# Moving the tail of a batch and the conversions of weights and inputs to later places in a software pipeline

## What was changed

It moves calls to other chunks of the iteration, in three of the engines' programs. No operation is added or removed.

ScalarE:

```diff
-                        if c == 5 and 1 <= k <= last:
+                        if c == 7 and 1 <= k <= last:
                             attT_out(l * B + k - 1)
```

VectorE (`after` is called at the end of each chunk, behind the residual):

```diff
                 def after(k, c):
-                    if c == 6 and k - 2 >= 0 and l < 3:
+                    if c == 9 and k - 2 >= 0 and l < 3:
                         normalise_batch(2 * l + 1, k - 2)
                         if l == 2:
                             amax(k - 2)
...
-                    if c in (6, 8) and l == 0 and k - 2 >= 0:
-                        quantise_input(k - 2, (c - 6) // 2)
+                    if c in (10, 11) and l == 0 and k - 2 >= 0:
+                        quantise_input(k - 2, c - 10)
...
-                    if l == 0 and (k, c) in ((0, 6), (0, 8), (1, 8)):
-                        quantise_weight(2 * k + (c == 8) - (k == 1))
-                    if c == 8 and l == 2 and k == 1:
+                    if c == 10 and l == 0 and k in (-1, 0, 1):
+                        quantise_weight(k + 1)
+                    if c == 10 and l == 2 and k == 1:
                         quantise_weight8()
...
-                        if c == 3 and k >= 1:
+                        if c == 5 and k >= 1:
                             normalise(l * B + k - 1, 1)
-                        if c == 7 and k >= 1 and l < 3:
+                        if c == 9 and k >= 1 and l < 3:
                             residual_read(k - 1)
                             residual(k - 1)
-                        if c == 7 and k >= 1 and l == 3:
+                        if c == 9 and k >= 1 and l == 3:
                             last_residual(k - 1)
                         after(k, c)
```

TensorE:

```diff
-                        if c == 2 and k >= 1:
+                        if c == 3 and k >= 1:
                             turn_sums(l * B + k - 1, 1)
-                        if c == 4 and k >= 1:
+                        if c == 6 and k >= 1:
                             att_transposed(l * B + k - 1)
                         if c == 7 and 0 <= k + 1 < B:
                             turn_maxima(k + 1)
-                        if c == 6 and k >= 1:
+                        if c == 8 and k >= 1:
                             project(l * B + k - 1)
```

## The computation

```python
def fp4_quant_dequant(x):                       # blocks of 16
    xb = x.reshape(shape[:-1] + (shape[-1] // 16, 16))
    scale = jnp.maximum(jnp.max(jnp.abs(xb), axis=-1, keepdims=True) / 6.0, 1e-12)
    idx = jnp.searchsorted(_MID, jnp.abs(xb / scale))
    return (_GRID[idx] * jnp.sign(xb) * scale).reshape(shape)

def fp4_linear(x, w):
    return jnp.einsum('bsk,nk->bsn', fp4_quant_dequant(x), fp4_quant_dequant(w))

logits = einsum('bhqd,bhkd->bhqk', query, key_) / sqrt(8)
attn = softmax(logits, axis=-1)
out = einsum('bhqk,bhkd->bhqd', attn, value)
y = concat_heads(out) @ Wo + bo

# per layer l; layer 1 masks by addition, layer 2 by a 0/1 mask, layer 3 by padding
x = x + tanh(g_xattn[l]) * xattn_l(layernorm(x), ctx)
x = x + tanh(g_ffn[l]) * ffn_l(layernorm(x))
# ffn_0: fp4_linear(silu(fp4_linear(n, w_gate)) * fp4_linear(n, w_up), w_down)
# ffn_1: one expert, relu; ffn_2: fp8 linear; ffn_3: 16 routed and 2 shared experts
```

## Where the time went without the edit

| | before |
|---|---|
| time, median of 3 runs | 872.37 us (869.63 to 880.9) |
| the profiled execution, its own time | 872.37 us |
| its span in the profile | 870.2 us |
| TensorE matmul busy | 651.4 us (75%) |
| VectorE busy | 573.0 us (66%) |
| ScalarE busy | 296.6 us (34%) |
| GpSimd busy | 298.9 us (34%) |

### Its profile

The page is one execution under the profiler, slowest core; times in us unless marked ns, Lnnn a source line. Parts: engine busy times, 40 slices in busy tenths (PEclk is TensorE's granted clock), DMA queues, the critical chain, the costliest instruction groups (busy, mean ns, idle before and its releaser), DMA issues. The chain is left out here.

```text
span 870.2 us, 9974 instructions
## 1 busy us (share of the span) xinstructions
PE 651.4 (75%) x2926; PEld 405.3 (47%) x2926; DVE 573.0 (66%) x1438; ACT 296.6 (34%) x547; POOL 298.9 (34%) x590
## 2 busy tenths in 40 slices
PE   5677785656558999888388884137877979889997
PEld 4333333434436566455244431014334656667775
DVE  7565687998834446349655655765566788888755
ACT  3033352112111343433014342010434645545554
POOL 6101232435541221226404352241022254554554
PEclk9577696778757999999569997555888989999999
DMA  8754320000031332201404531021520123242432
GB/s 266 150 160 131 62 75 22 0 1 1 1 92 40 106 107 44 83 8 39 140 16 133 146 72 30 0 70 54 155 71 4 50 74 97 86 135 85 135 108 61
DMA packets 67989, 67.71 MB, mean 78 GB/s; under 512 B 25119, under 2 KB 48223, under 8 KB 67552
## 3 DMA queue, kind: packets, MB, share of 16 engines
q1 hardware_dynamic: 61406, 64.64, 26.8%
q10 hardware_dynamic: 6530, 2.44, 1.1%
HBM read 50.29 MB, written 17.60 MB: 78 GB/s over the span
## 5 line engine op out<-in xcount | busy, mean ns | idle before, releaser
L1080 DVE TENSOR_REDUCE mraw<-ps 128x4 f32<-128x308 f32 x256 | 115.9, 476 | 99.0 <-PE ps L1423 43.6
L700 ACT ACTIVATE PT<-ps 110x512 f32<-110x512 f32 x192 | 111.3, 596 | 168.9 <-PE ps L1451 81.9
L1423 PE MATMUL ps<-KG,QG 98*128 98x308 f32 x256 | 112.9, 477 | 42.5 <-DVE mraw L1080 29.8
L616 POOL TENSOR_TENSOR sg<-sg,cb 128x512 f32<-128x512 f32 x64 | 84.3, 1320 | 76.4 <-ACT sg L817 73.4
L1451 PE MATMUL ps<-QG,KG 128*110 128x512 f32 x192 | 95.4, 514 | 15.9 <-DMA QG<-mT 11.8
L1423 PEld LDWEIGHTS ps<-KG,QG 98*128 98x128 f32 x256 | 60.4, 241 | 92.1 <-DVE mraw L1080 64.3
L540 POOL TENSOR_TENSOR nt<-nhv,rs 128x4 f32<-128x4 f32 (+1 forms) x99 | 25.0, 252 | 163.5 <-DVE rs L929 157.9
L1279 DVE TENSOR_TENSOR ps<-ps,sg 128x512 f32<-128x512 f32 x72 | 50.3, 698 | 38.9 <-POOL sg L616 35.8
L1471 PE MATMUL ps<-PT,VN 128*18 128x512 f32 x512 | 74.5, 657 | 0.0
L483 POOL CAST mhl<-mraw 128x64 fp32r<-128x64 f32 x16 | 4.9, 304 | 202.5 <-DVE mraw L1080 189.8
L948 DVE TENSOR_SCALAR xn<-x,mv,rs 128x128 f32<-128x128 f32 x128 | 55.4, 495 | 15.3 <-POOL rs L543 15.1
(11 more groups left out here) (272 smaller groups left out, 1437.2 us busy)
## 6 DMA issues: line engine op xcount, KB each, us to landing
cb<-c_parts SPq DMA_DIRECT2D x64, 256.0 KB, 3.3
QG<-q_parts SPq DMA_DIRECT2D x48, 256.0 KB, 4.0
KG<-k_parts SPq DMA_DIRECT2D x48, 154.0 KB, 3.0
q_parts<-hiT SPq DMA_DIRECT2D x14, 256.0 KB, 2.1
q_parts<-loT SPq DMA_DIRECT2D x14, 256.0 KB, 2.2
k_parts<-kmH SPq DMA_DIRECT2D x16, 154.0 KB, 2.3
k_parts<-kmL SPq DMA_DIRECT2D x16, 154.0 KB, 2.4
VN<-v_parts SPq DMA_DIRECT2D x16, 144.0 KB, 2.5
```

What stands on the lines that cost most here:

```text
L616: pool.tensor_tensor(sg[:, n % 3, :], sg[:, n % 3, :], cb[:, k % CRING, :], ALU.mult).then_inc(sc_done, 1)
L700: act.activation(PT[0:w, q % PTR, :], ps[0:w, 4 + q % 2, :], ACT.Exp, scale=SCALE[l]).then_inc(exp_done, 1)
L1080: dve.tensor_reduce(mraw[:, n % 2, i, g * HG:(g + 1) * HG], ps[:, u % 2, 0:GK].rearrange("p (h k) -> p h k", k=K), AX_X, ALU.max).then_inc ...
L1423: ins = pe.matmul(o, QG[0:KS, n % 3, g, q], KG[0:KS, n % 3, g, :], start=True, stop=l not in (1, 2))
```

## Forecast, written ahead of the run

The prediction took the sum to be made of waits, with VectorE the tight engine in the first layer. Its terms -3 +3 +11 -2 gave +9 us, so 881 us, range 866 to 896.

## Timing with the edit

Run time went up by 0.83%.

| | before | after |
|---|---|---|
| time, median of 15 runs each | 875.24 us (867.86 to 880.9) | 881.56 us (879.91 to 884.26) |
| ratio, 95% interval | | 1.0083, 1.0062 to 1.0104 |
| span of the profiled execution | 870.2 us | 876.8 us (its own time 878.89 us) |
| start of the last residual of the first layer | 142.34 us | 151.04 us |
| start of the last residual of the first feed-forward | 246.01 us | 255.33 us |

What follows compares the result with a forecast made beforehand.

Steps and rivals of the forecast that it cites:

- the first weight conversion: First layer: moves into VectorE's 5.33 us gap and nearly vanishes; TensorE's 3.31 us wait for the fourth normalised input goes, minus 3 us.
- the second iteration loses 3 us: First layer, after the second batch: projection and residual come about 2.5 us later, the third weight conversion follows, plus 3 us.
- from there to the last residual plus 11 us: First layer, third and fourth iterations: VectorE idles some 5 and 4 us before an 8.6 us block, delaying the softmax division.
- the other three layers give 2 us: Other layers: small waits around the division spared, about 1 us per iteration, partly given back by later residual; together minus 2.

## Afterwards

### Why the prediction was right in its number and where it missed

The prediction said 881 us and slightly slower; 881.56 us were measured, a ratio of 1.0083. The main cause of the loss is the order of work on VectorE in the second half of the first attention: the 4 bit conversion of the feed-forward's input, two halves of about 3.7 us per batch, was put behind the residual, and the projection that the residual waits for was itself put two chunks later. VectorE waits 6.21 and 6.39 us for the projection in the third and fourth iteration, with the conversions queued behind, and the division by the softmax sums comes after them all. TensorE then waits 8.56 and 8.79 us for that division before it can turn the next sums, where it waited 0.93 us (for ScalarE) and 4.40 us (for the division) before. With the input conversions alone put back the last residual of that layer came 9.0 us earlier (142.04 for 151.04 us), 7.3 us of it behind the first residual, from where on the orders differ, and the kernel took 876.14 us, ratio 1.0007. With the tail alone put back it came 5.7 us earlier and the kernel took 876.39 us, ratio 1.0007.

The Trainium skill, "TensorE: Matmul & The Clock Gate", section "Architectural detail: the array is 16× 32×32, not 1× 128×128", states that ScalarE's and VectorE's queues are strictly first in, first out. The trace agrees: the sums were turned at 112.39 us in 0.61 us, the division that reads them stands behind both halves and starts at 123.35 us, and TensorE had been idle for 8.56 us by 124.32 us.

Point by point:

- Predicted: the first weight conversion, some 5 us, falls into VectorE's wait of 5.33 us and TensorE's wait of 3.31 us goes, minus 3 us. Right in place and way, too small: the sum took the size of one wait of TensorE. At the first residual the changed kernel was 3.70 us ahead of the kernel before, and the kernel with the first layer changed alone, the same order up to there, 5.09 us. With this one conversion moved alone the lead at that point was 5.15 us, the layer ended 6.0 us earlier (136.37 for 142.34 us) and the kernel took 867.04 us, ratio 0.9890; with all three weight conversions moved 863.46 us, ratio 0.9863.
- Predicted: the second iteration loses 3 us, since projection, residual and third weight conversion come later before the next maxima. This step failed. TensorE's wait for the maxima did grow from 3.61 to 5.58 us, but the changed kernel was still 3.71 us ahead at the end of that wait (90.90 for 94.61 us) and 2.90 us at the second residual: a loss of 0.8 us. What the prediction left out is that the later tail also took a wait away in the same iteration. The division no longer stands between the maxima, and TensorE's wait of 1.36 us for them at 80.70 us is gone; it is there in the traces with the first layer's tail at its old chunks and missing in those with the late tail. That it makes up for the growth is read from the traces and was not tested alone.
- Predicted: from there to the last residual plus 11 us, from VectorE idling ahead of a block of conversions. Measured plus 11.6 us: from 2.90 us ahead to 8.70 us behind; with the first layer changed alone plus 11.5. The two parts stand beside each other more than they multiply: against the kernel with only the weights moved (136.99 us), the late tail adds 5.05 us, the late inputs 8.31 us, both 14.05 us, each with an uncertainty of some 1.5 us.
- Predicted: the other three layers give 2 us. The two traces give 2.1 us, but of mixed parts: 2.84 us lost at the entry of the second feed-forward, 1.6 us from there to the end of layer 2's attention, 4.2 us won in the last attention and 2.0 us behind it, the rest small. None of these is shown to come from the change: the entry took 12.9 and 13.4 us in two of the five kernels that have layer 1 as before, and the last attention differed by 2.5 us among kernels with the same tail. With the first layer changed alone the ratio was 1.0059, against 1.0083 for the whole change, and the intervals overlap (1.0029 to 1.0089, 1.0062 to 1.0104): whether the other layers give or take is not shown. The last layer's tail moved alone gave 0.9969 with an interval up to 1.0005.

So the mechanism of the loss was right, and that the number was met to 0.6 us was luck. In the first layer the prediction had -3, +3 and +11, together plus 11 us; the traces have -3.7, +0.8 and +11.6, together plus 8.7 us, and both larger misses point the same way. The whole change was forecast as plus 9 us and measured as plus 6.3 us between the medians and 6.6 us between the spans. The forecast started from 872.37 us, the median of 3 runs, and the median of 15 is 875.24 us: a start 2.9 us too low made up for a change some 2.7 us too large. Over the whole program the change is a gain of 1.4% (the weights) and a loss of 2.2% (1.0083 against 0.9863), and the loss is the larger.

What stays open: the weights moved gained 5.35 us in the first layer and 12 us by the ratio. The rest lies in stages whose order did not change. There the granted clock differs from execution to execution (the last section): the four executions of that kernel had 0.831 to 0.835, those of the kernel before 0.807 to 0.838, and the profiled execution of the kernel with the first conversion alone moved, at 0.819, was 6.0 us ahead at the end of the first attention and only 1.8 us in its span. Why the moved weights favour the higher clock was not found. A part of the gain in the first layer goes with the clock as well: up to the first residual the same 116 matmuls kept TensorE busy for 29.7 us at 0.75 before and for 27.7 us at 0.81 with the weights moved.

### What to carry to other kernels

In a software pipeline with one in-order queue per engine, look for the engine's own gaps and put work that waits for nothing into them: one 5 us conversion moved into a gap, which stands while a transfer is awaited, ended the layer 6.0 us earlier and gave a ratio of 0.9890. On an engine without slack do not put such work behind a step that waits for another engine, above all not where a third engine waits for what comes after it; here that cost some 8 us in one layer, and delaying the step itself some 5 us. Where the engine has slack its longer waits cost nothing that shows: layer 1 took 127.15 us with the late tail and 127.97 us without. Read the order of waits and work on the tight engine for each iteration, and price each move alone before moving all together. And forecast the change, not the time: the start of a sum is a measurement too, and 3 runs had it 2.9 us off here.

### What the runs showed of the hardware

The same kernel does not meet the same clock in each execution. Among the executions of the kernel before, one took 866.40 us with a mean granted clock of 0.838 and one 878.83 us with 0.814; with the first weight conversion alone moved one took 860.35 us at 0.843 and one 870.53 us at 0.819. So 10 to 12 us of an unchanged program go together with the clock, more than most parts of this change.

One place can be seen. From the last projection of layer 1 to the first result of the second feed-forward, before and then after (stretch, length, busy us and instructions of TensorE, its weight loads, VectorE, ScalarE and GpSimd, granted clock, DMA share, GB/s):

```profile
374.00:384.40 10.40, 8.60 (x49) 6.19 (x50) 4.63 (x18) 3.84 (x6) 2.48 (x12) 1.00 0.01 2
```

```profile
382.50:395.80 13.30, 11.50 (x49) 7.44 (x50) 5.67 (x23) 3.84 (x6) 2.50 (x12) 0.72 0.01 1
```

The same 49 matmuls took 10.4 us at full clock and 13.3 us at 0.72, part of the stretch at half clock. Eight of them show the price by themselves:

```profile
376.09 3.70 PE L1608 MATMUL ps<-xnT,w1s 128*128 128x512 f32 x8 [0.69 <-ACT xnT L642]
```

```profile
385.04 6.09 PE L1608 MATMUL ps<-xnT,w1s 128*128 128x512 f32 x8 [0.69 <-ACT xnT L642]
```

With the weights alone moved the stretch ran at 1.00 in 10.5 us, with the first of them alone moved at 0.72 in 13.4 us, though both have layer 1 in the order of before. TensorE had done the same in both. The 5 us in which the clock fell in one of them and not in the other, near the end of layer 1's attention, first with all weights moved, then with the first alone:

```profile
361.00:365.00 4.00, 2.29 (x18) 0.95 (x16) 2.13 (x7) 0.60 (x1) 0.74 (x4) 1.00 0.54 143
365.00:366.00 1.00, 0.31 (x3) 0.17 (x2) 0.46 (x2) 0.60 (x1) 0.00 (x0) 1.00 0.00 0
```

```profile
362.20:366.20 4.00, 2.29 (x18) 0.95 (x16) 2.13 (x7) 0.60 (x1) 0.77 (x4) 1.00 0.53 144
366.20:367.20 1.00, 0.31 (x3) 0.17 (x2) 0.46 (x2) 0.60 (x1) 0.00 (x0) 0.62 0.00 0
```

TensorE was busy for 2.29 of 4 us in both, and in the next microsecond, with the same three matmuls in 0.31 us, one kept the clock of 1.00 and the other fell to 0.62. From the last residual to the first result the five kernels with layer 1 as before took 10.46, 10.46, 10.47, 12.91 and 13.37 us, the three others 13.30, 13.30 and 13.85 us. So these 2.8 us cannot be put down to the later tail, as the two traces of before and after alone would suggest; whether it makes the fall likelier is not shown.

The Trainium skill, "TensorE: Matmul & The Clock Gate", section "Part 1: The HAM clock gate (the 'warmup' mystery)", states that the array is clocked at either 1.2 or 2.4 GHz and that the window in which its activity is watched is free-running and does not reset when the kernel starts. The trace agrees with the two levels, since the 4 us right after the layer's end stand at 0.50 in the kernel after and at 1.00 in the kernel before. That the window is free-running is not shown by a run here; the spread between executions of one kernel, and the two stretches above, fit it.
